# A decoder kernel's expert stage: two groups of six and two tiles in place of four and four

## What was changed

The tile counts of the groups become a tuple, `SIZE = (6, 2)`. The number of units of a group follows from its tiles: 19 and 11, again 30. The DRAM area of an expert's rows becomes six tiles long in both groups, so the clearing at the start writes 3 MB per group instead of 2. Buffers of the routing are cut to each group's size. `JOBS` and `URGENCY` are replaced, which gives every engine another order.

```diff
-TG = 4
-NGRP = NT // TG
-REGION = TG * P
-NU = (2 * TG * P + E * (P - 1)) // P
-UNITS = NGRP * NU
+SIZE = (6, 2)
+NGRP = len(SIZE)
+FIRST = [sum(SIZE[:g]) for g in range(NGRP)]
+GROUP = [g for g in range(NGRP) for _ in range(SIZE[g])]
+REGION = max(SIZE) * P
+UNITS_OF = [(2 * n * P + E * (P - 1)) // P for n in SIZE]
+UNITS = sum(UNITS_OF)
+UNIT = [(g, j) for g in range(NGRP) for j in range(UNITS_OF[g])]
...
-    "A0 A1 A2 A3 B0 A4 B1 B2 B3 A5 A7 A6 B4 B5 B7 B6 D1 D0 D2 D3 D5 D4 D7 D6").split()]
+    "A0 A1 A2 A3 B0 B1 A4 B2 A5 B3 A6 B4 A7 B5 B7 B6 D0 D1 D2 D3 D4 D5 D6 D7").split()]
...
 URGENCY = {
-    'W': 100, 'X': -10, 'Y': -30, 'add': 100, 'best': 100, 'bias': -100, 'blend0': -100, 'blend1': -30,
...
+    'X': 10, 'Y': 300, 'add': -300, 'best': 100, 'bias': 30, 'blend0': -300, 'blend1': -10, 'comb': 100,
...
-        add("scat", i, "pool", 1.0, [("slots", i // (2 * TG)), ("pnorm", i // 4)])
-        add("gath", i, "pool", 1.0, [("Y", u + i // (2 * TG) * NU) for u in range(NU)])
+        add("scat", i, "pool", 1.0, [("slots", GROUP[i // 2]), ("pnorm", i // 4)])
+        add("gath", i, "pool", 1.0, [("Y", u) for u in range(UNITS) if UNIT[u][0] == GROUP[i // 2]])
...
-                sp.dma_start(d["xg"][g].rearrange("(p c r) n -> p c (r n)", p=P, c=2 * TG),
-                             zeros[:, :].unsqueeze(1).to_broadcast([P, 2 * TG, 512])).then_inc(cleared, 16)
+                sp.dma_start(d["xg"][g].rearrange("(p c r) n -> p c (r n)", p=P, c=2 * max(SIZE)),
+                             zeros[:, :].unsqueeze(1).to_broadcast([P, 2 * max(SIZE), 512])).then_inc(cleared, 16)
```

More of the change, by code:

```diff
@@ L45 @@
 NB = 4
-TG = 4
-NGRP = NT // TG
-REGION = TG * P
-NU = (2 * TG * P + E * (P - 1)) // P
-UNITS = NGRP * NU
+SIZE = (6, 2)
[6 more added lines that the diff above has]
+UNIT = [(g, j) for g in range(NGRP) for j in range(UNITS_OF[g])]
+UNITS_END = [sum(UNITS_OF[:g + 1]) for g in range(NGRP)]
 HALVES = UNITS * 2
@@ L58 @@
 JOBS = [(j[0], int(j[1])) for j in (
-    "A0 A1 A2 A3 B0 A4 B1 B2 B3 A5 A7 A6 B4 B5 B7 B6 D1 D0 D2 D3 D5 D4 D7 D6").split()]
+    "A0 A1 A2 A3 B0 B1 A4 B2 A5 B3 A6 B4 A7 B5 B7 B6 D0 D1 D2 D3 D4 D5 D6 D7").split()]
 URGENCY = {
-    'W': 100, 'X': -10, 'Y': -30, 'add': 100, 'best': 100, 'bias': -100, 'blend0': -100, 'blend1': -30,
[L63 to L71, removed]
+    'X': 10, 'Y': 300, 'add': -300, 'best': 100, 'bias': 30, 'blend0': -300, 'blend1': -10, 'comb': 100,
+    'down': 30, 'exps': -30, 'gTin': 30, 'gadd': 100, 'gate': -10, 'gath': -100, 'gelu': -10, 'gnorm': 100,
+    'got': 100, 'gstats': -30, 'h': 30, 'ha0': -10, 'ha1': -30, 'lgcopy': 30, 'logits': 30, 'mix': 100,
+    'nodes0': -300, 'nodes1': 100, 'norm': -100, 'out': 100, 'pT': 30, 'pTin': 100, 'params': -300,
+    'pickT': -10, 'pickin': 100, 'pnorm': -100, 'proj': -10, 'prstd': 300, 'pstats': -30, 'qkvout': 300,
+    'rank': -30, 'rms': -10, 'rotA': 30, 'rotB': -10, 'route': -30, 'rstd': 10, 'scat': -300, 'scores': -10,
+    'shift': -10, 'sim': 30, 'slots': -100, 'stats': -100, 'take': -10, 'text': -10, 'tn': -30, 'tnT': 30,
+    'tnin': 300, 'tnorm': 300, 'tp0': -300, 'tp1': -300, 'tpin0': 10, 'turn': -100, 'uo': -10, 'update': 300,
+    'values': 30, 'xT': 30, 'xTin': 300, 'xgT': 10, 'xgTin': -10, 'yT': -10, 'ysave': 300, 'zT': -10,
+    'zexp': 30, 'zh0': -300, 'zh1': 10, 'znorm': -30, 'zpow': -100,}
 LANDING = {'scat': 2.5, 'gath': 2.5, 'W': 4.5, 'X': 2.0, 'Y': 2.0}
@@ L147, in stages @@
         add("logits", q, "tensor", 0.1, [("pTin", q)], "Mp", [("lgcopy", q)])
-        add("lgcopy", q, "vector", 0.2, [("logits", q), ("mults", 2 * q // TG - 1)])
+        add("lgcopy", q, "vector", 0.2, [("logits", q), ("mults", GROUP[2 * q] - 1)])
     for g in range(NGRP):
-        add("route", g, "vector", 3.6, [("lgcopy", (g + 1) * TG // 2 - 1), ("rank", g - 1)])
+        add("route", g, "vector", 3.6, [("lgcopy", (FIRST[g] + SIZE[g]) // 2 - 1), ("rank", g - 1)])
         add("rank", g, "tensor", 0.6, [("route", g)], "Mp", [("slots", g)])
@@ L156, in stages @@
     for i in range(2 * NT):
-        add("scat", i, "pool", 1.0, [("slots", i // (2 * TG)), ("pnorm", i // 4)])
-        add("gath", i, "pool", 1.0, [("Y", u + i // (2 * TG) * NU) for u in range(NU)])
+        add("scat", i, "pool", 1.0, [("slots", GROUP[i // 2]), ("pnorm", i // 4)])
+        add("gath", i, "pool", 1.0, [("Y", u) for u in range(UNITS) if UNIT[u][0] == GROUP[i // 2]])
     for t in range(NT):
-        add("comb", t, "vector", 0.8, [("gath", 2 * t + 1), ("gath", 2 * t), ("mults", t // TG)])
+        add("comb", t, "vector", 0.8, [("gath", 2 * t + 1), ("gath", 2 * t), ("mults", GROUP[t])])
     for u in range(UNITS):
-        g = u // NU
+        g = UNIT[u][0]
         add("W", u, "sp", 0.8, [("slots", g), ("down", 2 * (u - WB) + 1)])
-        add("X", u, "sp", 0.8, [("scat", i + 2 * TG * g) for i in range(2 * TG)] + [("xgT", u - WB)])
+        add("X", u, "sp", 0.8, [("scat", i) for i in range(2 * NT) if GROUP[i // 2] == g] + [("xgT", u - WB)])
         add("xgT", u, "tensor", 0.15, [("X", u)], "Tp", [("xgTin", u)])
@@ L396, in build @@
         yr = sb("yr", [P, NT, 2, D])
[L398 to L409, removed]
+        def by_group(name, shape, dt=F32, shared=True):
+            if not shared:
+                return [sb(f"{name}{g}", shape(SIZE[g], UNITS_OF[g]), dt) for g in range(NGRP)]
+            shapes = [shape(n, u) for n, u in zip(SIZE, UNITS_OF)]
+            flat = sb(name, [P, max(int(np.prod(i[1:])) for i in shapes)], dt)
+            views = []
+            for i in shapes:
+                ap = flat[:, 0:int(np.prod(i[1:]))]
+                if len(i) == 3:
+                    ap = ap.rearrange("p (a b) -> p a b", b=i[2])
+                if len(i) == 4:
+                    ap = ap.rearrange("p (a b c) -> p a b c", b=i[2], c=i[3])
+                views.append(ap)
+            return views
@@ new lines, in build @@
+        base, hot, kept, zz, chosen = (by_group(n, lambda n, _: [P, 2, n, E]) for n in ("base", "hot", "kept", "zz", "chosen"))
+        thr, zsum, slot_f = (by_group(n, lambda n, _: [P, 2, n]) for n in ("thr", "zsum", "slot_f"))
+        mult = by_group("mult", lambda n, _: [P, 2, n], shared=False)
+        slot, home = (by_group(n, lambda n, _: [P, 2, n], I32, shared=False) for n in ("slot", "home"))
+        tied, absl, place = (by_group(n, lambda n, _: [P, n, E]) for n in ("tied", "absl", "place"))
@@ new lines, in build @@
+        first = by_group("first", lambda n, _: [P, n])
+        hot_b = by_group("hot_b", lambda n, _: [P, n * E], BF16)
+        shift_of, tiles_of, upto = (sb(n, [P, E]) for n in ("shift_of", "tiles_of", "upto"))
+        tri = sb("tri", [P, E, E])
+        past, past_n = (by_group(n, lambda _, u: [P, u, E]) for n in ("past", "past_n"))
+        expert, nth_of = (by_group(n, lambda _, u: [P, u]) for n in ("expert", "nth_of"))
+        tab = by_group("tab", lambda _, u: [P, 2, u], I32, shared=False)
@@ L476, in _ @@
             for g in range(NGRP):
-                sp.dma_start(d["xg"][g].rearrange("(p c r) n -> p c (r n)", p=P, c=2 * TG),
-                             zeros[:, :].unsqueeze(1).to_broadcast([P, 2 * TG, 512])).then_inc(cleared, 16)
+                sp.dma_start(d["xg"][g].rearrange("(p c r) n -> p c (r n)", p=P, c=2 * max(SIZE)),
+                             zeros[:, :].unsqueeze(1).to_broadcast([P, 2 * max(SIZE), 512])).then_inc(cleared, 16)
             def weights_in(u):
-                g, j = divmod(u, NU)
+                g, j = UNIT[u]
                 sp.wait_ge(C["tab_ready"], g + 1)
@@ L484, in weights_in @@
                     sp.wait_ge(C["down_mm"], 2 * (u - WB) + 2)
-                row = sp.value_load(tab[0:1, g, 0, j:j + 1], min_val=0, max_val=(E - 1) * P)
+                row = sp.value_load(tab[g][0:1, 0, j:j + 1], min_val=0, max_val=(E - 1) * P)
                 sp.dma_start(wbuf[:, u % WB, :], d["w"][bass.ds(row, P), :]).then_inc(w_loaded[u % WB], 16)
             def rows_in(u):
-                g, j = divmod(u, NU)
+                g, j = UNIT[u]
                 sp.wait_ge(C["tab_ready"], g + 1)
-                sp.wait_ge(scattered[g], 16 * 2 * TG)
+                sp.wait_ge(scattered[g], 16 * 2 * SIZE[g])
                 if u >= WB:
                     sp.wait_ge(C["xgT_mm"], u - WB + 1)
-                row = sp.value_load(tab[0:1, g, 1, j:j + 1], min_val=0, max_val=E * REGION - P)
+                row = sp.value_load(tab[g][0:1, 1, j:j + 1], min_val=0, max_val=E * REGION - P)
                 sp.dma_start(xg[:, u % WB, :], d["xg"][g][bass.ds(row, P), :]).then_inc(xg_loaded[u % WB], 16)
             def rows_out(u):
-                g, j = divmod(u, NU)
+                g, j = UNIT[u]
                 sp.wait_ge(C["y_saved"], u + 1)
@@ L557, in scatter @@
                 t, k = divmod(i, 2)
-                g = t // TG
+                g = GROUP[t]
                 pool.wait_ge(C["slot_ready"], g + 1)
@@ L561, in scatter @@
                 pool.wait_ge(cleared, 16 * NGRP)
```

(116 more changed lines are left out.)

## What the kernel has to compute

```python
x = x + _L0_attn_ref(_layernorm(x), ...)          # stage A: ternary-weight causal attention
x = x + _L0_xattn_ref(ctx, ctx, _layernorm(x), mask, ...)  # stage B: cross-attention
x = x + _L0_ffn_ref(_layernorm(x), ...)           # stage C: the experts, below
x = x + _L1_attn_ref(_layernorm(x), ...)          # stage D: linear attention
x = x + _L1_xattn_ref(_layernorm(x), ctx)         # adds the best-matching context row
x = x + _L1_ffn_ref(_layernorm(x), ...)           # fixed-point MLP with a piecewise GELU

# _L0_ffn_ref: 8 experts, the best two of each token
logits = x @ gate_w
mult, sel = _sparse_mixer_routing(logits)
w = jnp.sum(mult[:, :, None] * (sel[:, :, None] == jnp.arange(E)[None, None, :]), axis=1)
h = jax.nn.silu(jnp.einsum('th,ehf->etf', x, w1)) * jnp.einsum('th,ehf->etf', x, w3)
out = jnp.einsum('etf,efh,te->th', h, w2, w)      # H = 128, F = 512
```

## Where the time went without the edit

| | before |
|---|---|
| time, median of 3 runs | 434.25 us (432.71 to 435.05) |
| time of the profiled execution | 437.25 us |
| its span in the profile | 435.1 us |
| mean granted TensorE clock | 0.972 |
| TensorE matmul busy | 392.2 us (90%) |
| VectorE busy | 285.7 us (66%) |
| ScalarE busy | 193.1 us (44%) |
| GpSimd busy | 158.3 us (36%) |
| filler matmuls (line 875) | 508, 129.0 us of the TensorE time |

### One profiled run, no edit

How to read it: one execution, slowest core, us unless ns; L and a number is a source line. 1 busy time by engine, 2 the same in 40 slices (tenths; PEclk the granted TensorE clock), 3 DMA queues, 4 the chain that set the end, 5 groups by cost and what they waited for, 6 DMA issues and landing times.

```text
span 435.1 us, 8797 instructions
## 1 busy us (share of the span) xinstructions
PE 392.2 (90%) x2876; PEld 302.1 (69%) x2876; DVE 285.7 (66%) x883; ACT 193.1 (44%) x564; POOL 158.3 (36%) x190
## 2 busy tenths in 40 slices
PE   0799999999999989999856959999989789999898
PEld 0357776776777669999756848899964377965454
DVE  3888888879957983464661255436459977467861
ACT  1225455654444348764432425645435365314410
POOL 4366121208200532143383485223437731101430
PEclk9999999999999999999997988999999996999999
DMA  8900000000000242547746646444511000000000
GB/s 277 404 29 2 2 2 2 2 2 0 2 2 2 96 177 70 161 146 239 231 157 234 205 144 196 139 124 146 174 59 43 7 2 13 14 2 0 2 14 12
DMA packets 19708, 38.42 MB, mean 88 GB/s; under 512 B 2128, under 2 KB 13008, under 8 KB 19536
## 3 DMA queue, kind: packets, MB, share of 16 engines
q1 hardware_dynamic: 17456, 34.61, 24.3%
q0 software_dynamic: 1024, 2.10, 1.6%
q10 hardware_dynamic: 1184, 1.16, 0.8%
HBM read 30.13 MB, written 7.73 MB: 87 GB/s over the span
## 4 chain that ended last, share of the span: by engine, by line
PE 55%; DVE 14%; issue 12%; POOL 7%; DMA 7%; ACT 2%; SPq 1%; POOLq 0%; ACTq 0%; DVEq 0%
PE FU L875 13%; PE FU L648 9%; PE Op L772 8%; PE AC L659 5%; PE Sp L748 3%; PE Sp L724 2%; POOL xg L562 2%; POOL yr L572 2%; DMA wbuf<-in_w 2%; PE Sp L721 2%; PE Sp L728 2%; PE Sp L746 2%; DMA text<-in_ctx 2%; PE Mp L869 2%; DVE mx L1228 2%
## 5 line engine op out<-in xcount | busy, mean ns | idle before, releaser
L875 PE MATMUL FU<-causal_b,identb 128*128 128x512 bf16 x508 | 129.0, 386 | 0.1
L875 PEld LDWEIGHTS FU<-causal_b,identb 128*128 128x128 bf16 x508 | 50.5, 101 | 42.4 <-issue 2.6
L648 PE MATMUL FU<-xgT,wbuf 128*128 128x128 f32 x480 | 64.9, 286 | 11.5 <-DMA wbuf<-in_w 7.3
L540 POOL TENSOR_TENSOR hh<-hh,uu 128x256 f32<-128x256 f32 x60 | 43.3, 730 | 78.1 <-DVE hh L1370 78.0
L648 PEld LDWEIGHTS FU<-xgT,wbuf 128*128 128x128 f32 x480 | 60.3, 200 | 13.4 <-DMA wbuf<-in_w 9.3
L1370 DVE SCALAR_TENSOR_TENSOR hh<-th,FU 128x256 f32<-128x256 f32 x60 | 24.9, 419 | 62.9 <-ACT uu L892 57.7
L534 POOL TENSOR_TENSOR rstd<-powed,minus_half 128x1 f32<-128x1 f32 (+1 forms) x36 | 22.6, 633 | 109.4 <-DVE powed L1091 87.6
L772 PEld LDWEIGHTS Op<-vbd,pT 128*128 128x128 f32 x384 | 46.7, 198 | 2.2 <-DVE x L1262 0.7
L772 PE MATMUL Op<-vbd,pT 128*128 128x36 f32 x384 | 47.1, 280 | 0.2 <-DVE x L1262 0.2
L902 ACT ACTIVATE th<-FU 128x256 f32<-128x256 f32 x60 | 23.1, 384 | 43.2 <-PE FU L648 32.4
L659 PE MATMUL AC<-wbuf,hh 128*128 128x128 f32 x240 | 36.1, 287 | 3.2 <-POOL hh L540 2.3
(11 more groups left out here) (249 smaller groups left out, 701.1 us busy)
## 6 DMA issues: line engine op xcount, KB each, us to landing
wbuf<-in_w SPq DMA_DIRECT2D x30, 768.0 KB, 4.5
xg<-zeros SPq DMA_DIRECT2D x2, 2048.0 KB, 14.5
xg<-xg SPq DMA_DIRECT2D x30, 64.0 KB, 2.2
yg<-ys SPq DMA_DIRECT2D x30, 64.0 KB, 3.8
params<-in_params SPq DMA_DIRECT2D x1, 1626.0 KB, 11.3
consts<-in_consts ACTq DMA_DIRECT2D x1, 617.0 KB, 7.2
x<-in_x ACTq DMA_DIRECT2D x1, 512.0 KB, 5.1
text<-in_ctx SPq DMA_DIRECT2D x1, 512.0 KB, 7.9
```

What stands on the lines that cost most here:

```text
L540: nc.gpsimd.tensor_tensor(hh[:, u % NB, :], hh[:, u % NB, :], uu[:, u % NB, :], ALU.mult)\
L648: ins = mm(FU[:, v % 2, 256 * part + P * i:256 * part + P * i + P], wbuf[:, u % WB, c:c + P], xgT[:, u % 2, :], start=True, stop=True)
L875: mm(FU[:, 0, :], identb[:, :], causal_b[:, :].unsqueeze(1).to_broadcast([P, 8, 64]), start=True, stop=True)
```

## Timing with the edit

Slower: a run takes 3.2% more time than it did.

The changed kernel is slower: 449.83 us, median of 10 runs (445.71 to 454.12), against 434.65 us (10 runs) of the kernel before. The medians are about 15 us apart; the ratio is 1.032, 95% interval 1.028 to 1.037, and is formed from the means of the fast runs, without the slowest run of each kernel (454.12 and 440.01 us). The profiled span went from 435.1 to 446.2 us.

The account below looks back on a forecast made before the run. No engine was taken to bound the whole; a chain sets the end: attention, one group's experts, its gathers, D jobs, four last pairs. Sum: 434 + 3 - 30 = 407 us, range 388 to 430.

Parts of the forecast that it names:

- 3 us, by which the second group's gathers would come later: Second group's gathers, near the end: predicted near 333 us against 329.6 before, entered in the sum as plus 3 us.
- 30 us for the work that would no longer be left behind them: After the second group's gathers: two D jobs at 8 us each and one pair at about 14 us fewer, 30 us.
- Two more B jobs lie ahead of the first group: Before the first unit: two B jobs at 8 us each, four scatters 5 us; first unit from 164.4 to about 185.
- The units' work beside the A and B jobs: Experts' start: of the A and B jobs, only B7 and B6 were left to run beside the first group's 19 units.
- The 19 units alone go at 3.9 us each: First group's experts: 19 units at the pace of the stretch from 200 to 220 us, 3.9 us each, 74 us.
- six D jobs may start at once: After the first group's gathers: six D jobs free instead of four, so two D jobs and one pair fewer later, 30 us.
- The first gather 9 us later: End of the first group's experts: the first gather at about 263 us instead of 254.
- The gap between the groups closes: Between the groups' units: group two is routed early, so the gap closes; counted in the pace, without its own size.
- The rival: units without fillers let the clock fall: First group's 19 units: nearly alone at clock 0.84, 6 us each, adding 40 us, end at 447; slower given 0.13.
- The larger clearing is off the path: Clearing at the start: 6 MB against 4, said to end long before the first scatter, so no time was added.

## Afterwards

### Why the prediction was wrong

The forecast was 407 us, faster; the kernel took 449.8 against 434.65. The main cause of the loss is the late start of the experts. With six tiles the first group waits for the B job of tile 5, and its first unit moved from 164.3 to 200.9 us. With tiles 4 and 5 freed from that wait, the same six-and-two kernel took 426.3 us, against 447.9 with the wait and its priorities (`URGENCY`) searched as long, with its job list kept; and even groups, both orders searched in full, took 439.75 us with this wait added against 423.4 without it. That is 15 to 22 us for the start, and no loss that these runs can tell for the uneven groups themselves.

The forecast added to the 434 us of before 3 us, by which the second group's gathers would come later, and took off 30 us for the work that would no longer be left behind them. Both terms failed. The second gathers began at 345.7 us where it had been 326.8: 18.9 us later, by the late start. From there to the end of the span it was 100.5 us, against 108.3 before: 7.8 us less, not 30. And the 30 were not there for an early start either: the kernel freed from the wait needed 105.0 us from its second gathers to the end, even groups under a searched order 104.5. So the late start made the kernel slower, and without it the forecast's gain is still missing: 426.3 us for six and two tiles, 423.4 for four and four, both under searched orders. Point by point:

- *Two more B jobs lie ahead of the first group, 16 us, and four more scatters, 5 us; the first unit at 185.* This step failed. B3, the last job that the group of four needed, stood ninth in the list, B5 stands fourteenth: five places. B3 added its result at 127.7 us, B5 at 168.1, that is 40.4 us or 8.1 us a place. The 8 us were about right for a place, the count was not: besides B4 and B5, the jobs A5, A6 and A7 now run before the group's last input is there. The scatters were over-priced: from the row numbers to the first unit it was 19.8 us before and 21.7 after, 2 us more and not 5. Between the B job's result and the row numbers, 5.7 us were gained (16.8 before, 11.1 after). Together the first unit came 36.6 us later, not 21.
- *The units' work beside the A and B jobs.* The forecast still had the jobs B7 and B6 run beside the units; when the first unit started, at 200.9 us, they were done. The A and B jobs end at 203 us before and 201 us after, so the stage did not grow; but 7.9 units had begun inside it before and 0.6 did after. The 7.3 that fell out had to be done behind it. From the last B job to the end the kernel took 435.1 - 203.1 = 232.0 us before and 446.2 - 201.1 = 245.1 after: 13 us more, with these units in it.
- *The 19 units alone go at 3.9 us each.* Nearly: 284.7 - 200.9 = 83.8 us, 4.4 each, 10 us over the 74 of the sum. TensorE's waits for weights were 7.2 us of this stretch, and 5.1 between first unit and first gather before.
- *After the first gather six D jobs may start at once, so two D jobs and a pair fewer remain at the end, 30 us.* This step failed too, and it is the larger miss, 22 us. Freedom to start is not time to run. D jobs follow one another on the same buffers and engines: the six freed first added their results from 316.9 to 377.9 us, 12.2 us apart, while the four behind the last gathers of before had been 7.0 us apart (369.7 to 390.6). The first group's gathers themselves, twelve now, went out over 25.9 us between the units' work on GpSimd, where the eight of before had taken 8.8. By the time the last unit was saved three D jobs had passed their scores, not six, where before four had; and no pair had passed its last stage in either kernel. With the early start the six came 12.6 us apart (292.0 to 355.1), so this is not the late start's doing.
- *The first gather 9 us later, at 263 instead of 254.* It came at 284.7. The 254 was the fifth of eight gathers in the trace of before, the one that the chain passes through; the first stood at 249.1, so it came 35.6 us later. From the first gather to the end it was 186.0 us before and 161.5 after, a gain of 24.5, where the forecast, with the gathers at 263 and the end at 407, needed 144.
- *The gap between the groups closes.* It did: between the first TensorE instruction of the last unit of the first group and that of the next unit lay 15.4 us before (219.0 to 234.4) and 3.8 after (265.4 to 269.1). That gain, and the shorter second group, are in these 24.5 us; they did not make up for the 35.6 us lost at the first gather. The two sum to the 11.1 us between the spans.
- *The rival: units without fillers let the clock fall, 6 us a unit, the end at 447.* Its time was nearly right by luck; its mechanism did not appear. The units went at 4.4 us each, not 6. TensorE's granted clock, of its two levels 1.2 and 2.4 GHz, was on average 0.98 of the upper one over the stretch of the 19 units, against 0.92 over the same stretch before:

```profile
202.00:285.00 83.00, 66.20 (x496) 59.33 (x494) 38.84 (x121) 35.98 (x129) 41.48 (x55) 0.92 0.58 184
```

```profile
202.00:285.00 83.00, 67.48 (x530) 62.08 (x530) 29.76 (x95) 36.36 (x128) 33.87 (x46) 0.98 0.70 218
```

(Before, then after: busy time and count of TensorE, its weight loads, VectorE, ScalarE and GpSimd, then clock, DMA share, GB/s.) Where it fell, TensorE had just sat idle: 0.63 from 216 to 220 us, behind a wait of 2.65 us for weights, and 0.57 from 288 to 296, at the change of groups, behind waits of 1.95 and 1.13 us for GpSimd. At the other four loads of the chain it sat idle for less than 1 us, and from 224 to 288 us the clock was 1.00. The Trainium skill, "TensorE: Matmul & The Clock Gate", section "HAM oscillation — how this bites in real kernels", tells of matmul bursts that start at the lower clock because waits for DMA part them. The trace agrees at the one long wait for weights; at the others the matmuls were hardly parted.

- *The larger clearing is off the path.* It was: the DMA moved 2 GB/s from 40 to 60 us, and the first scatter is at 179.6.

The new order is not the cause. Six and two tiles under the old order took 483.4 us, so the new one gave back 34 us; searching it again gave 447.9.

### What to carry to other kernels

Before a group is made larger, count in the issue order how many places later its last input stands, not how many inputs are added, and see what its work was hidden under: units that started beside another stage have to be paid for once they start behind it. The place is a first estimate only: with the six-and-two groups under the old order the last input stands fourteenth too, and the group was routed at 194.0 us, not 179.2. Freed work counts as saved only where an engine has room for it before the end. And where an issue order is tuned to a structure, compare structures with the order searched equally for each: here an order made for other groups cost 483.4 - 447.9 = 35 and 469.3 - 423.4 = 46 us, more than the late start did, and the even groups themselves went from 434.4 to 423.4 us by order alone.

### What was not expected

The lone stretch did not lose the clock: 0.98 with 67.5 of 83 us busy and no fillers, while 0.92 was granted in the same stretch before with 66.2 us busy. Busy time alone does not tell the two apart, but the idle stretches differ: in the trace of before the clock was 0.61 from 232 to 240 us, behind waits of 2.6, 1.4 and 2.2 us, and 0.60 from 256 to 264, behind one of 3.5 us for VectorE; after, the longest wait up to 300 us was 2.65 us. No run changed these waits alone, so that they are the cause is not shown. In the lone stretch the DMA moved 218 GB/s on average over 83 us, not the 404 GB/s of the second slice in the profile of before, and the units still waited 7.2 us for weights; whether a further weight buffer would shorten them was not tried either.
